# Moving a row-maximum copy from VectorE to ScalarE, and reordering ScalarE's and TensorE's turns, in a two-layer head-pair attention

## The chip, the cores and the metric

The kernel runs on one core of a Trainium2 chip, as one launch. The metric is the device time of that launch in microseconds (us), taken as the median of several runs. TensorE (PE in the rows) multiplies matrices, VectorE (DVE) and ScalarE (ACT) do elementwise work and reductions, GpSimd (POOL) does more elementwise work, and each of them takes its own instructions strictly in the order in which the program gives them. They wait for each other through semaphores.

## What is computed

The reference is a stack of four blocks on x (8 sequences of 256 tokens, 128 features), each a cross-attention to a context (8 x 256 x 96) and then a feed-forward part, both behind a tanh gate:

```
x = x + tanh(g_xattn[n]) * xattn_n(layernorm(x), ctx)
x = x + tanh(g_ffn[n])   * ffn_n(layernorm(x))
```

The change touches the cross-attention of layers 1 and 3 alone. Both have 16 heads of 64 dimensions:

```
q = x @ Wq;  k = ctx @ Wk;  v = ctx @ Wv         # 16 heads of 64
attn = softmax(q @ k.T / 8);  out = attn @ v @ Wo + bo
```

All numbers are float32. The kernel keeps that accuracy with float16 pairs: a tensor is split into a high part (rounded to float16) and a low part (what is left), and a product is the sum of three float16 products.

## The kernel before, in words

`attention_pairs` (L782) is called for layer 1 and again for layer 3. Its work is cut into **halves**: one half is two heads of one sequence (256 queries against 256 keys). A layer has NH = 64 halves; two halves make a **unit** (two heads, two sequences), of which there are 32. Each engine runs a loop over steps i from -3 to 65 that is written out by hand; in step i it works on several halves at different stages:

- TensorE: `scores(i+1)`, twelve matmuls of q and k (L862) and then eight (L870) that subtract the row maxima, whose last one signals `st_ready`; `max_scores(i+2)`, four matmuls of the high parts alone (L883), which the maximum is taken from; `queries_keys(i+3)` (L895 to L900); in even steps `turn` (L946, transposes of a finished unit's output), in odd steps `values` (L910 to L912) and `project` (L958 to L962); then `weighted(i)`, 24 matmuls of probabilities and values (L934 to L938). Between the first and the second head of `weighted(i)` stands `max_rows(i+2)` (L917), one matmul that turns the maxima of half i+2 into rows. It waits for `m_done`.
- VectorE: `normalised(i-1)` (L1042, L1044), `largest(i+2)` (L1051, the maximum over 1024 columns, signals `m_done`), `queries_keys(i+3)` (L1065, the low parts), `turned` (L1072) or `values` (L1079) (low parts again), and last `max_rows(i+2)` (L1059, copies the 128x128 of maxima out of PSUM, signals `r_done`).
- ScalarE: `exps(i+1)` (L991), `queries_keys(i+3)` (L1004, high parts, which VectorE's L1065 waits for), `turned` (L1010) or `values` (L1016), and last `highs(i+1)` (L998, the high part of the probabilities).
- GpSimd: the low part of the probabilities of each half (L847, two instructions), after `highs`.

The wait that gives the order around the change on TensorE is in `scores`: `pe.wait_ge(r_done, i + 1)` stands between the twelve matmuls and the eight. Buffers of maxima (`NM`, `MR`) are two deep, those of q and k four deep.

Of the kernel before, what the change touches and what calls it, by code (L numbers as in the profile page):

```python
# [24 lines left out]
ACT = mybir.ActivationFunctionType  # L25
# [3 lines left out]
P = 128  # L29
# [8 lines left out]
SEQ = 256  # L38
# [743 lines left out]
def attention_pairs(nc, M, layer):  # L782
# [3 lines left out]
    SB, MB, UB, YB, QKB, TVB = 0, 2, 4, 5, 6, 7  # L786
    VW = 66
    ps = M.ps
    (wq_hi, wq_lo), (wk_hi, wk_lo), (wv_hi, wv_lo), (wo_hi, wo_lo) = (M.split[layer][k] for k in "qkvo")

    with ExitStack() as ctx:
# [11 lines left out]
        MR = sb("max_rows", [P, 2, P], F16)  # L803
# [11 lines left out]
        r_ready, r_done = sem("max_rows_ready"), sem("max_rows_done")  # L815
# [6 lines left out]
        def is_half(i):  # L822
            return 0 <= i < NH
# [9 lines left out]
        with nc.Block() as block:  # L833
# [16 lines left out]
            @block.tensor  # L850
            def _(pe):
                def scores(i):
                    pe.wait_ge(qk_done, i + 1)
                    if i >= 1:
                        pe.wait_ge(exp_done, i)
                    s = i % 4
                    for kt in range(2):
                        ks = slice(SEQ + kt * P, SEQ + (kt + 1) * P)
                        for j, (k, q) in enumerate(((QK_hi, QK_hi), (QK_hi, QK_lo), (QK_lo, QK_hi))):
                            for h in range(2):  # L860
                                rows = slice(64 * h, 64 * h + 64)
                                nc.tensor.matmul(ps[:, SB + h, kt * SEQ:(kt + 1) * SEQ], k[rows, s, ks],  # L862
                                                 q[rows, s, 0:SEQ], start=kt + j == 0, stop=False,
                                                 skip_group_check=True)
                    pe.wait_ge(r_done, i + 1)
                    for kt in range(2):
                        for t in range(2):
                            for h in range(2):
                                rows = slice(64 * h, 64 * h + 64)
                                ins = nc.tensor.matmul(ps[:, SB + h, kt * SEQ + t * P:kt * SEQ + (t + 1) * P],  # L870
                                                       M.pick[rows, t, :], MR[rows, i % 2, :],
                                                       start=False, stop=t == 1, skip_group_check=True)
                    ins.then_inc(st_ready, 1)
# [46 lines left out]
                def weighted(i):  # L920
                    u, j = divmod(i, 2)
                    pe.wait_ge(v_done, u + 1)
                    if i >= 1:
                        pe.wait_ge(o_done, i)
                    for h in range(2):
                        if h == 1 and is_half(i + 2):
                            max_rows(i + 2)
                        pe.wait_ge(lo_done, 2 * i + h + 1)
                        for t in range(2):
                            o = ps[:, UB, (2 * t + h) * VW:(2 * t + h) * VW + 65]  # L930
                            for kt in range(2):
                                cols = slice(kt * SEQ + t * P, kt * SEQ + (t + 1) * P)
                                v, vl = V_hi[:, u % 2, 2 * j + kt, h, 0:65], V_lo[:, u % 2, 2 * j + kt, h, :]
                                nc.tensor.matmul(o, p_hi[:, i % 2, h, cols], v, start=h + t + kt == 0, stop=False,  # L934
                                                 skip_group_check=True)
                                nc.tensor.matmul(o[:, 0:64], p_hi[:, i % 2, h, cols], vl, start=False, stop=False,  # L936
                                                 skip_group_check=True)
                                ins = nc.tensor.matmul(o, p_lo[:, i % 2, h, cols], v, start=False, stop=kt == 1,  # L938
                                                       skip_group_check=True)
                    ins.then_inc(av_done, 1)  # L940
# [26 lines left out]
                for i in steps:  # L967
                    if is_half(i + 1):
                        scores(i + 1)
                    if is_half(i + 2):  # L970
                        max_scores(i + 2)
                    if is_half(i + 3):
                        queries_keys(i + 3)
                    if i % 2 == 0 and is_unit(i // 2 - 1):
                        turn(i // 2 - 1)
                    if i % 2 and is_unit((i + 1) // 2):
                        values((i + 1) // 2)
                    if is_half(i + 2) and not is_half(i):
                        max_rows(i + 2)
                    if i % 2 and is_unit((i - 3) // 2):  # L980
                        project((i - 3) // 2)
                    if is_half(i):
                        weighted(i)

            @block.scalar
            def _(act):
                def exps(i):
                    act.wait_ge(st_ready, i + 1)
                    if i >= 2:
                        act.wait_ge(lo_done, 2 * i - 2)  # L990
                    nc.scalar.activation(p[:, i % 2], ps[:, SB:SB + 2, :], ACT.Exp, scale=1.0 / QS  # L991
                                         ).then_inc(exp_done, 1)

                def highs(i):
                    act.wait_ge(exp_done, i + 1)
                    if i >= 2:
                        act.wait_ge(av_done, i - 1)
                    nc.scalar.activation(p_hi[:, i % 2], p[:, i % 2], ACT.Copy).then_inc(hi_done, 1)  # L998

                def queries_keys(i):  # L1000
                    act.wait_ge(qk_ready, i + 1)
                    if i >= 4:
                        act.wait_ge(st_ready, i - 3)
                    nc.scalar.activation(QK_hi[:, i % 4, :], ps[:, QKB, :], ACT.Copy).then_inc(qkhi_done, 1)  # L1004

                def turned(u):
                    act.wait_ge(t_ready, u + 1)
                    if u >= 2:
                        act.wait_ge(y_ready, u - 1)
                    nc.scalar.activation(OT_hi[:, u % 2, :], ps[:, TVB, :], ACT.Copy).then_inc(thi_done, 1)  # L1010

                def values(u):
                    act.wait_ge(v_ready, u + 1)
                    if u >= 2:
                        act.wait_ge(av_done, 2 * u - 2)
                    nc.scalar.activation(V_hi[:, u % 2, :, :, 0:64],  # L1016
                                         ps[:, TVB, :].rearrange("p (k h d) -> p k h d", k=TQ, h=2),
                                         ACT.Copy).then_inc(vhi_done, 1)

                act.wait_ge(set_up, 2)  # L1020
                for i in steps:
                    if is_half(i + 1):
                        exps(i + 1)
                    if is_half(i + 3):
                        queries_keys(i + 3)
                    if i % 2 == 0 and is_unit(i // 2 - 1):
                        turned(i // 2 - 1)
                    if i % 2 and is_unit((i + 1) // 2):
                        values((i + 1) // 2)
                    if is_half(i + 1):  # L1030
                        highs(i + 1)

            @block.vector
            def _(dve):
# [12 lines left out]
                def largest(i):  # L1047
                    dve.wait_ge(m_ready, i + 1)
                    if i >= 2:
# [1 line left out]
                    nc.vector.tensor_reduce(NM[:, i % 2, :].rearrange("p (h r) -> p h r", h=2)[:, :, 0:2],  # L1051
                                            ps[:, MB:MB + 2, :].rearrange("p h (t k) -> p h t k", t=2),
                                            AX.X, ALU.max, negate=True).then_inc(m_done, 1)

                def max_rows(i):
                    dve.wait_ge(r_ready, i + 1)
                    if i >= 2:
                        dve.wait_ge(st_ready, i - 1)
                    nc.vector.tensor_copy(MR[:, i % 2, :], ps[:, MB, 0:P]).then_inc(r_done, 1)  # L1059

                def queries_keys(i):
                    dve.wait_ge(qkhi_done, i + 1)
# [28 lines left out]
                for i in steps:  # L1091
                    if is_half(i - 1):
                        normalised(i - 1)
                    if is_half(i + 2):
                        largest(i + 2)
                    if is_half(i + 3):
                        queries_keys(i + 3)
                    if i % 2 == 0 and is_unit(i // 2 - 1):
                        turned(i // 2 - 1)
                    if i % 2 and is_unit((i + 1) // 2):  # L1100
                        values((i + 1) // 2)
                    if i % 2 and is_unit((i - 3) // 2) and (i - 3) // 2 % NP == NP - 1:
                        add((i - 3) // 2 // NP)
                    if is_half(i + 2):
                        max_rows(i + 2)
        retire(nc, sems)


# [1612 lines left out]
```

## Time and profile before

| | |
|---|---|
| median of 3 runs | 2250.74 us (2248.89 to 2253.11) |
| the profiled execution: its time | 2250.74 us |
| the profiled execution: its span | 2248.8 us (1.9 us lie outside it) |
| TensorE busy over the span | 1827.6 us (81%) |
| VectorE busy | 1592.4 us (71%) |
| ScalarE busy | 1259.9 us (56%) |
| GpSimd busy | 823.7 us (37%) |
| mean granted clock of TensorE | 0.896 of full |
| maxima of the pair layers (L1051) | 128 instructions, from 353.0 us to 2085.6 us |

The shares are means over stages with different limits, so they say little about one loop. The two calls of `attention_pairs` lie at about 350 to 605 us and 1838 to 2098 us of the span; everything else is other layers' work, which the change doesn't touch. Within a call the pattern repeats every two steps, so a window of a few microseconds in the middle stands for nearly all of it.

### The profile page before, as it was taken

How to read it: one execution, taken by the hardware profiler on the slowest of the kernel's cores; microseconds unless marked ns; L12 is line 12 of the kernel's file. 1: busy time of each engine (PE TensorE's matmuls, PEld its weight loads, DVE VectorE, ACT ScalarE, POOL GpSimd, SP SyncE). 2: the span in 40 equal slices, each digit the busy share in tenths (PEclk: the TensorE clock that was granted, in tenths of full speed). 3: DMA queues.
4: the chain of work that ended last, by engine and by line, in shares of the span. 5: the costliest groups of instructions: out<-in, count | busy, mean ns of one | idle time of the engine just before them, and what ended most of it. 6: DMA issues, size and time to landing. Idle time of an engine off the chain costs nothing. (4 is left out here: it accounts for less than half of the span.)

```text
span 2248.8 us, 52727 instructions
## 1 busy us (share of the span) xinstructions
PE 1827.6 (81%) x20185; PEld 1245.7 (55%) x20185; DVE 1592.4 (71%) x3109; ACT 1259.9 (56%) x1647; POOL 823.7 (37%) x775
## 2 busy tenths in 40 slices
PE   1799537999739499999999999999836849999497
PEld 1344326888637245555555555555536728888354
DVE  3667367888754478787777887778534548888598
ACT  2367316777634156666666666666614528778221
POOL 1100005556532333344434343434552335655200
PEclk9779768999869589999999999999957869999699
DMA  5401100000140200000000000000122110000000
GB/s 167 76 7 11 24 0 2 3 3 3 30 128 21 56 6 13 10 9 10 10 12 11 10 10 10 10 13 6 31 84 57 31 40 3 3 3 3 10 15 27
DMA packets 95328, 54.81 MB, mean 24 GB/s; under 512 B 43518, under 2 KB 88809, under 8 KB 94999
## 3 DMA queue, kind: packets, MB, share of 16 engines
q1 hardware_dynamic: 86900, 42.51, 7.8%
q0 software_dynamic: 3584, 6.36, 0.9%
q10 hardware_dynamic: 4610, 2.71, 0.5%
q8 instruction: 162, 2.65, 0.5%
q14 instruction: 72, 0.58, 0.1%
HBM read 30.16 MB, written 13.75 MB: 20 GB/s over the span
## 5 line engine op out<-in xcount | busy, mean ns | idle before, releaser
L1396 POOL TENSOR_TENSOR aw_p_lo<-aw_p,aw_p_hi 128x512 f16<-128x512 f32 x256 | 302.6, 1182 | 494.8 <-ACT aw_p_hi L1347 494.7
L1345 ACT ACTIVATE aw_p<-ps 128x1024 f32<-128x1024 f32 x256 | 262.1, 1024 | 260.0 <-PE ps L1254 260.0
L1432 DVE TENSOR_REDUCE aw_max_part<-ps 128x1 f32<-128x512 f32 x512 | 349.6, 685 | 76.8 <-PE ps L1222 74.3
L847 POOL TENSOR_TENSOR ap_p_lo<-ap_p,ap_p_hi 128x512 f16<-128x512 f32 x256 | 290.7, 1156 | 207.3 <-issue 193.5
L1271 PE MATMUL ps<-ctx_hi_lo,aw_p_hi 128*128 128x194 f16 x2048 | 290.8, 247 | 1.1 <-DVE aw_p_lo L1444 0.7
L1444 DVE TENSOR_TENSOR aw_p_lo<-aw_p,aw_p_hi 128x512 f16<-128x512 f32 x256 | 267.4, 1045 | 22.4 <-ACT aw_p_hi L1347 22.4
L1274 PE MATMUL ps<-ctx_hi_lo,aw_p_lo 128*128 128x97 f16 x2048 | 279.4, 207 | 0.0
L1347 ACT ACTIVATE aw_p_hi<-ps 128x1024 f16<-128x1024 f32 x256 | 260.7, 1018 | 0.0
L1222 PE MATMUL ps<-ctxT_hi,aw_queries 96*128 96x512 f16 x512 | 204.1, 400 | 35.8 <-DVE aw_max_part L1432 35.2
L1274 PEld LDWEIGHTS ps<-ctx_hi_lo,aw_p_lo 128*128 128x128 f16 x2048 | 200.3, 98 | 26.3
L1271 PEld LDWEIGHTS ps<-ctx_hi_lo,aw_p_hi 128*128 128x128 f16 x2048 | 199.8, 98 | 4.6 <-issue 3.7
L1249 PE MATMUL ps<-aw_queries,aw_keys 128*128 128x512 f16 x512 | 194.9, 381 | 0.0
L1250 PE MATMUL ps<-aw_queries,aw_keys 128*128 128x512 f16 x512 | 194.4, 380 | 0.0
L1051 DVE TENSOR_REDUCE ap_neg_max<-ps 128x4 f16<-128x1024 f32 x128 | 156.7, 1224 | 45.5 <-PE ps L883 45.5
L991 ACT ACTIVATE ap_p<-ps 128x1024 f32<-128x1024 f32 x128 | 131.0, 1024 | 95.2 <-PE ps L870 95.2
L998 ACT ACTIVATE ap_p_hi<-ap_p 128x1024 f16<-128x1024 f32 x128 | 134.8, 1053 | 0.0
L463 POOL TENSOR_TENSOR ln_rstd<-ln_var_eps,neg_half 128x8 f32<-128x8 f32 x12 | 20.1, 1674 | 311.0 <-DVE ln_var_eps L445 275.5
L2257 POOL DMA_INDIRECT result_scratch<-sf_y,sf_token_at x64 | 63.7, 995 | 159.0 <-ACT sf_y L2447 144.3
L934 PE MATMUL ps<-ap_v_hi,ap_p_hi 128*128 128x65 f16 x1024 | 113.6, 194 | 4.5 <-POOL ap_p_lo L847 4.3
L1222 PEld LDWEIGHTS ps<-ctxT_hi,aw_queries 96*128 96x128 f16 x512 | 49.7, 97 | 121.6 <-DVE aw_max_part L1432 59.9
L936 PE MATMUL ps<-ap_v_lo,ap_p_hi 128*128 128x64 f16 x1024 | 113.5, 193 | 0.0
L938 PE MATMUL ps<-ap_v_hi,ap_p_lo 128*128 128x65 f16 x1024 | 113.0, 193 | 0.0
(414 smaller groups left out, 4907.6 us busy)
## 6 DMA issues: line engine op xcount, KB each, us to landing
sf_weights_raw<-in_L_w SPq DMA_DIRECT2D x24, 256.0 KB, 3.7
slot_scratch<-at_empty_rows SPq DMA_DIRECT2D x16, 260.0 KB
sf_fetched<-slot_scratch SPq DMA_DIRECT2D x16, 260.0 KB, 2.9
sf_weights_raw<-in_L_w SPq DMA_DIRECT2D x8, 512.0 KB, 3.5
x_norm<-result_scratch SPq DMA_DIRECT2D x8, 256.0 KB, 3.8
aw_queries<-aw_queries SPq DMA_DIRECT2D x32, 64.0 KB, 1.9
aw_queries<-aw_q_lo SPq DMA_DIRECT2D x32, 64.0 KB, 2.0
raw<-in_L_q SPq DMA_DIRECT2D x3, 512.0 KB, 12.3
```

Of the source, the lines that this page charges most:

```text
L847: nc.gpsimd.tensor_tensor(p_lo[:, i % 2, h, :], p[:, i % 2, h, :], p_hi[:, i % 2, h, :], ALU.subtract).then_inc(lo_done, 1)
L1051: nc.vector.tensor_reduce(NM[:, i % 2, :].rearrange("p (h r) -> p h r", h=2)[:, :, 0:2], ps[:, MB:MB + 2, :].rearrange("p h (t k) -> p h t ...
L1222: nc.tensor.matmul(ps[:, bank, :], S1[0:DC, b % 4, t * P:(t + 1) * P], M.ct_hi[0:DC, kb * QB:(kb + 1) * QB], start=True, stop=True).then_i ...
L1249: nc.tensor.matmul(o, K1[:, ks], S1[:, c, :], start=True, stop=False)
L1250: nc.tensor.matmul(o, K2[:, ks], S2[:, c, :], start=False, stop=False)
L1271: nc.tensor.matmul(ps[:, bank, at:at + 2 * VW - 2], p_hi[:, n % 3, cols], M.cv[:, kt, 0:2 * VW - 2], start=kt == 0 and t % 2 == 0, stop=False,
L1274: ins = nc.tensor.matmul(ps[:, bank, at:at + DA], p_lo[:, n % 3, cols], M.cv[:, kt, 0:DA], start=False, stop=kt == NT - 1, skip_group_chec ...
L1345: nc.scalar.activation(p[:, n % 2, :].rearrange("p (b q) -> p b q", b=2), s, ACT.Exp, scale=1.0 / QS).then_inc(p_done, 1)
L1347: nc.scalar.activation(p_hi[:, n % 3, :].rearrange("p (b q) -> p b q", b=2), s, ACT.Exp, scale=1.0 / QS).then_inc(hi_done, 1)
L1396: nc.gpsimd.tensor_tensor(p_lo[:, n % 3, QB:], p[:, n % 2, QB:], p_hi[:, n % 3, QB:], ALU.subtract).then_inc(lo_b, 1)
L1432: nc.vector.tensor_reduce(mpart[:, b % 2, k:k + 1], ps[:, bank, :], AX.X, ALU.max).then_inc(m_done, 1)
L1444: nc.vector.tensor_tensor(p_lo[:, n % 3, 0:QB], p[:, n % 2, 0:QB], p_hi[:, n % 3, 0:QB], ALU.subtract).then_inc(lo_a, 1)
```

## The change

Four edits in `attention_pairs`, for both layers:

1. The copy `max_rows` leaves VectorE's program and becomes an ACTIVATE Copy in ScalarE's, for the same tile and with the same semaphores.
2. ScalarE's order in a step becomes exps(i+1), highs(i+1), max_rows(i+2), queries_keys(i+3), turned or values.
3. TensorE's `max_rows(i+2)` leaves the middle of `weighted(i)` and comes ahead of `project` and `weighted(i)`.
4. In `scores` the wait for `r_done` comes ahead of all twenty matmuls, and the eight matmuls of each key tile follow the six of the same tile.

```
             def _(pe):
                 def scores(i):
+                    pe.wait_ge(r_done, i + 1)
                     pe.wait_ge(qk_done, i + 1)
...
-                                                 q[rows, s, 0:SEQ], start=kt + j == 0, stop=False,
-                                                 skip_group_check=True)
-                    pe.wait_ge(r_done, i + 1)
-                    for kt in range(2):
+                                                 q[rows, s, 0:SEQ], start=j == 0, stop=False, skip_group_check=True)
...
                     for h in range(2):
-                        if h == 1 and is_half(i + 2):
-                            max_rows(i + 2)
                         pe.wait_ge(lo_done, 2 * i + h + 1)
...
-                    if is_half(i + 2) and not is_half(i):
+                    if is_half(i + 2):
                         max_rows(i + 2)
...
+                def max_rows(i):
+                    act.wait_ge(r_ready, i + 1)
+                    if i >= 2:
+                        act.wait_ge(st_ready, i - 1)
+                    nc.scalar.activation(MR[:, i % 2, :], ps[:, MB, 0:P], ACT.Copy).then_inc(r_done, 1)
...
                     if is_half(i + 1):
                         exps(i + 1)
+                        highs(i + 1)
+                    if is_half(i + 2):
+                        max_rows(i + 2)
                     if is_half(i + 3):
                         queries_keys(i + 3)
...
-                    if is_half(i + 1):
-                        highs(i + 1)
...
-                def max_rows(i):
-                    dve.wait_ge(r_ready, i + 1)
-                    if i >= 2:
-                        dve.wait_ge(st_ready, i - 1)
-                    nc.vector.tensor_copy(MR[:, i % 2, :], ps[:, MB, 0:P]).then_inc(r_done, 1)
...
-                    if is_half(i + 2):
-                        max_rows(i + 2)
```

## Rows read from the trace of the kernel before

**Rows 1.** Busy time by engine, middle of both calls; PEclk 1.00 is full clock.

```profile
core 0: us, PE busy (x) PEld busy (x) DVE busy (x) ACT busy (x) POOL busy (x), PEclk, DMA share, GB/s
366.00:596.00 230.00, 222.84 (x4126) 189.85 (x4123) 197.95 (x363) 183.20 (x240) 135.53 (x120) 1.00 0.01 3
1850.00:2080.00 230.00, 221.97 (x4096) 188.72 (x4095) 197.13 (x361) 183.09 (x240) 136.26 (x120) 1.00 0.01 3
```

**Rows 2.** Waits, 366 to 596 us: waiting <- releaser: us, times, longest.

```profile
ACT ap_p L991 <- PE ps L870: 44.7, 60, 1.1
PEld ps L870 <- DVE ap_max_rows L1059: 16.1, 33, 0.5
PE ps L870 <- DVE ap_max_rows L1059: 6.7, 29, 0.2
```

**Rows 3.** Timeline of TensorE: start us, length us, engine, line, instruction.

```profile
503.77 0.22 PE L958 MATMUL ps<-wo_hi,ap_o_turned_hi 128*128 128x128 f16 x1
...
504.80 0.22 PE L917 MATMUL ps<-ident,ap_neg_max 128*128 128x128 f16 x1
...
505.31 0.28 PE L862 MATMUL ps<-ap_qk_hi 64*128 64x256 f16 x2
...
505.98 0.39 PE L870 MATMUL ps<-ap_max_rows,pick 64*128 64x128 f16 x8
...
507.18 0.60 PE L946 MATMUL ps<-ident,ap_o 128*128 128x128 f32 x4
507.62 0.19 PE L934 MATMUL ps<-ap_v_hi,ap_p_hi 128*128 128x65 f16 x1
...
508.50 0.28 PE L862 MATMUL ps<-ap_qk_hi 64*128 64x256 f16 x2
...
509.05 0.27 PE L862 MATMUL ps<-ap_qk_hi,ap_qk_lo 64*128 64x256 f16 x2
509.56 0.40 PE L870 MATMUL ps<-ap_max_rows,pick 64*128 64x128 f16 x8 [0.23 <-DVE ap_max_rows L1059]
```

**Rows 4.** Timeline of ScalarE, an even step.

```profile
506.41 1.02 ACT L991 ACTIVATE ap_p<-ps 128x1024 f32<-128x1024 f32 x1 [0.90 <-PE ps L870]
507.38 0.60 ACT L1004 ACTIVATE ap_qk_hi<-ps 128x512 f16<-128x512 f32 x1
507.88 0.59 ACT L1010 ACTIVATE ap_o_turned_hi<-ps 128x512 f16<-128x512 f32 x1
508.35 1.06 ACT L998 ACTIVATE ap_p_hi<-ap_p 128x1024 f16<-128x1024 f32 x1
510.00 1.02 ACT L991 ACTIVATE ap_p<-ps 128x1024 f32<-128x1024 f32 x1 [0.58 <-PE ps L870]
```

**Rows 5.** Timeline of VectorE, the same step.

```profile
505.42 0.18 DVE L1042 RECIPROCAL ap_rden<-ps 128x4 f32<-128x4 f32 x1
505.63 0.42 DVE L1044 TENSOR_TENSOR ap_o<-ps,ap_rden 128x256 f32<-128x256 f32 x1
506.62 1.22 DVE L1051 TENSOR_REDUCE ap_neg_max<-ps 128x4 f16<-128x1024 f32 x1 [0.57 <-PE ps L883]
508.01 0.69 DVE L1065 TENSOR_TENSOR ap_qk_lo<-ps,ap_qk_hi 128x512 f16<-128x512 f32 x1 [0.16 <-ACT ap_qk_hi L1004]
508.62 0.68 DVE L1072 TENSOR_TENSOR ap_o_turned_lo<-ps,ap_o_turned_hi 128x512 f16<-128x512 f32 x1
509.22 0.28 DVE L1059 CAST ap_max_rows<-ps 128x128 f16<-128x128 f32 x1
509.42 0.17 DVE L1042 RECIPROCAL ap_rden<-ps 128x4 f32<-128x4 f32 x1
```

**Rows 6.** Timeline of GpSimd, the same step.

```profile
509.54 2.27 POOL L847 TENSOR_TENSOR ap_p_lo<-ap_p,ap_p_hi 128x512 f16<-128x512 f32 x2 [1.63 <-issue]
```

**Rows 7.** Groups by line: an ACTIVATE of 128 columns elsewhere in the kernel.

```profile
L2447 ACT ACTIVATE sf_y<-ps,sf_share_at 128x128 f32<-128x128 f32 x64 | 18.1, 366 | 32.7 <-PE ps L2365 32.6
```

**Rows 8.** Busy time as in rows 1, in two stretches of other stages.

```profile
1790.00:1800.00 10.00, 7.20 (x81) 6.37 (x79) 5.22 (x8) 5.14 (x12) 3.84 (x4) 0.83 0.08 24
2160.00:2170.00 10.00, 8.58 (x81) 5.22 (x82) 9.57 (x32) 1.88 (x4) 0.16 (x1) 1.00 0.06 18
```

## The prediction

> **What bounds the loop now.** I read first the busy time in the middle of the two calls of `attention_pairs`, since the page's shares are means over all stages. Both calls look alike: in 230 us TensorE is busy 222 to 223 us, VectorE 197 to 198, ScalarE 183, GpSimd 136, and the granted clock is 1.00 (its 2.4 GHz level) throughout [rows 1]. The reader is to see that TensorE carries the loop and that VectorE has only 14% to spare. The waits show 60 exps in 230 us, so one step costs 3.83 us and a pair of steps 7.67 us; they also show TensorE's one real stall, the subtraction of the maxima (L870) waiting for VectorE's copy (L1059) [rows 2]. The timelines place it. Even steps go from exp to exp in 3.59 us (506.41 to 510.00) [rows 4], so odd ones take 4.08. The last of the twelve score matmuls starts at 509.05, the next would go 0.11 later, and L870 starts at 509.56 [rows 3], just behind the copy's end at 509.50 [rows 5]: a stall of 0.40 us. After the other step there is none (505.98 follows its scores at once). So the stall is 0.40 us in each pair, 64 pairs in two layers, 26 us in all. That is the most that curing it can give.
>
> **Why VectorE keeps up now.** Its order in a step is normalise, maximum, low parts of q and k, low parts of the output or values, copy [rows 5]. The low parts need ScalarE's high parts (L1004), which come straight after the exp, 0.97 us behind its start [rows 4]. They are ready almost when the maximum ends: VectorE waits 0.16 us for them, and otherwise only 0.17 to 0.57 us for the scores of the maximum. Nothing in this depends on L917 of the same step.
>
> **The change, part by part.**
>
> *The copy leaves VectorE.* 0.28 us long, but its successor starts 0.20 us behind it [rows 5]: 0.20 us less per step on VectorE.
>
> *The copy on ScalarE.* This form isn't in the trace. ScalarE's 1024 columns take 1.02 us and 512 take 0.60 [rows 4], 0.82 ns a column, so 128 make 0.28 us. The nearest row with 128 columns has 0.366 us, with a scale read from a tile [rows 7]; that is the upper bound. Below, 0.18, if only 0.1 of it shows behind its neighbour. Successors start 0.05 to 0.10 before an ACTIVATE's end [rows 4], so it delays what follows by 0.20. I take 0.28 long and 0.20 of delay. ScalarE's load rises from 3.05 us a step to 3.25, below what I find the step to be.
>
> *highs moves ahead.* GpSimd's low parts can start some 1 us earlier. GpSimd works 2.27 us in a step and idles 1.63 [rows 6], and TensorE hardly waits for it in the middle of a call, so this gives nothing but perhaps 0.3 us at each layer's end. Its price is on ScalarE: `highs` takes 1.06 us, and with the copy it now stands ahead of the high parts of q and k.
>
> *scores reordered.* The same twenty matmuls: 0. But the wait for the copy now stands ahead of all of them, so the 0.67 us of twelve matmuls (505.31 to 505.98 [rows 3]) no longer cover it. What covers it is `weighted`, which L917 now precedes. Copy's end plus wake-up is 0.33 + 0.28 + 0.06 = 0.67 us after L917's start, and `scores` comes 0.88 us after it even in an even step (507.62 to 508.50, old L917 included [rows 3]). Free, with 0.2 us to spare; where `highs` holds the copy up by 0.18 us (below), 0.03 are left, so a longer copy would show here.
>
> *L917 ahead of weighted.* This decides. TensorE now waits for the maximum with `project`, `weighted` and the next `scores` queued behind. And the copy, hence ScalarE's q and k high parts, waits for L917. That closes a loop that was open before. From the start of L917, start to start:
>
> - to the copy: matmul 0.22 and 0.04 to wake ScalarE (L870 ends at 509.96, exp at 510.00 [rows 3, 4]), and up to 0.1 for the weights of a matmul that has just waited: 0.33
> - copy to q and k high: 0.20
> - high to low on VectorE: 0.63 (507.38 to 508.01 [rows 4, 5])
> - low to output or value low: 0.61
> - that to the reciprocal: 0.60, where now the copy follows (508.62 to 509.22)
> - reciprocal to maximum: 0.21 (505.42 to 505.63), then 0.42 less 0.08 of overlap: 0.55
> - maximum to the next L917: 1.22, and 0.06 as from copy to L870: 1.28 [rows 3, 5]
>
> Sum 4.20 us a step against 3.83. VectorE idles 1.2 us in it, from the maximum's end to the q and k low parts, where it idled 0.16.
>
> Is anything longer? TensorE: the next maximum can start 1.31 us after `scores` (505.31 to 506.62 [rows 3, 5]), and `scores` starts 0.9 us (even) or 1.56 us (odd, 503.77 to 505.31 [rows 3]) after L917. The maximum starts 2.92 us after L917 in the loop, so in an odd step the two (1.56 + 1.31 = 2.87) just meet. ScalarE: after an odd step the exp starts 1.56 + 1.10 = 2.66 us behind L917 (505.31 to 506.41 is the 1.10), and exp and `highs` hold the copy until 1.02 + 0.03 + 1.06 less an overlap of 0.06 = 2.05 us later, so 4.71, where the loop would have it at 4.20 + 0.33 = 4.53. After an even step it binds not. A pair so costs 4.71 + (4.20 - 0.33) = 8.58 us against 7.67: 0.91 more.
>
> *The sum.* About 61 of a layer's 63 exp-to-exp distances have the whole loop, 60 pairs in two layers (the first and the last steps lack parts of it): 60 x 0.91 = 55 us. Against the profiled execution's own time, 2250.74 us (span 2248.8 and 1.9 outside), which is also the median of the runs: 2250.7 + 55 = 2305.7, say 2305. Bounds of the unseen: with the shorter copy and no lead for the weights the loop is 4.10 and the pair 4.71 + 3.77 = 8.48, +49 us; with the 0.366 us copy and 0.1 more on the wake-ups 4.40, then no longer bound by `highs`, 8.80, +68 us. With some microseconds for the ends, the likeliest case's own range is 2290 to 2325.
>
> **Rivals.**
>
> *The stall goes and nothing takes its place (faster).* L870 never waits, and L917 finds its maximum ready. The time would be 2250.7 - 26 = 2225. For it: the copy leaves the engine that was late with it. Against it: TensorE reaches L917 after 2.31 us from `scores` in an even step (505.31 to 507.62), 2.54 in an odd one (4.08 less 1.54) [rows 3], and the maximum, even undisturbed, ends at 1.31 + 1.22 + 0.06 = 2.59. It decides from the point where the loop is under 3.83 us, 0.37 less than I sum. Chance 0.07.
>
> *The two cancel.* The wait at L917 costs only the 0.28 us of an even step (2.59 less 2.31) and at most 0.05 of an odd one, 0.33 against the 0.40 saved: 2246 to 2252. It needs VectorE never late with the maximum, so a loop near 3.8 too. 0.05.
>
> *The granted clock falls.* TensorE would be idle 1.2 us in each pair. Two stretches of other stages show the granted clock beside such gaps: 0.83 where TensorE idled 2.8 of 10 us, so a third of the time at the 1.2 GHz level, and 1.00 where it idled 1.4 of 10 us [rows 8]. The new loop's gaps are nearer the second's. If it went like the first, the pair's 7.27 us of matmuls would take 14.5 at the low level: a third of the time at 14.5 and two thirds at 8.58 make 9.9 us a pair, 60 x 2.2 = +135 us, 2386. 0.05.
> The Trainium skill, "TensorE: Matmul & The Clock Gate", section "A second HAM failure mode: psum-queue depth-cycling", says that brief idling between groups of matmuls, coming again in every iteration, can make the clock swing. By that rule it is this rival's time that comes; the second row of rows 8, a loop with a gap in every round, does not bear it out.
>
> **How the numbers follow.** Main case 0.83, the others as given. Its own range grown towards both sides for hand-offs that the trace can't show in this order gives 2265 to 2340, some 8 in 10; below lie the two mild cases, above the clock. A difference of 0.2%, 4.5 us, is about what a measurement of this kernel can tell from none. Faster: 0.08 (the first rival, and a little of the second). Same: 0.04. Slower: 0.88.
>
> **What would show it.** Right: L917 waits for L1051 in nearly every step, about 0.3 us in even and 0.9 in odd ones, and L870 no more; VectorE's L1065 waits about 1.2 us for L1004 instead of 0.16; 230 us in a call's middle hold some 107 GpSimd low parts, not 120; VectorE under 80% busy, the clock still 1.00. Wrong: L917 without waits or L1065's wait still under 0.5 us (then the loop isn't closed), a copy on ScalarE far from 0.28 us, or a clock under 0.95.

## The result, and the profile after

The changed kernel takes 2306.94 us (median of 4 runs, 2303.5 to 2310.02) against 2251.65 us before (4 runs, 2248.89 to 2253.11): 1.0247 times as long, 95% interval 1.0228 to 1.0265. The profiled execution has a span of 2303.2 us, 54.4 more than before's 2248.8. The forecast was 2305 us, range 2265 to 2340.

Where the time went shows in the groups of the exps in each call, the changed kernel first, then the kernel before (count, lengths in ns, first to last start in us):

```profile
L987 ACT ACTIVATE ap_p<-ps x64: 1024/1024/1027, 356.6 to 623.2; 128x1024 f32<-128x1024 f32 x64
L987 ACT ACTIVATE ap_p<-ps x64: 1024/1024/1027, 1874.5 to 2141.6; 128x1024 f32<-128x1024 f32 x64
```

```profile
L991 ACT ACTIVATE ap_p<-ps x64: 1023/1024/1025, 356.9 to 598.4; 128x1024 f32<-128x1024 f32 x64
L991 ACT ACTIVATE ap_p<-ps x64: 1023/1024/1025, 1846.8 to 2088.8; 128x1024 f32<-128x1024 f32 x64
```

The 63 distances between exps take 266.6 and 267.1 us where they took 241.5 and 242.0: 50.2 us more in the two calls. The other 4.2 us lie outside, nearly all in stages that are the same in both kernels (from the last exp of layer 1 to the first of layer 3, 1251.3 us against 1248.4; from the last exp to the end, 161.6 against 160.0). They are not the change's doing: the span without the exp distances is 1765.3 us before and 1769.5 here, but 1765.4 when the changed kernel was profiled again (below), and it varies from 1758.5 to 1770.0 over all the kernels below. The sum of the exp distances, before 483.5 and after 533.7 us, is used below for each experiment, since it leaves out what varies elsewhere.

The middle of the first call, busy time per engine, as in [rows 1]:

```profile
366.00:596.00 230.00, 206.75 (x3717) 173.07 (x3714) 161.85 (x273) 177.93 (x272) 123.76 (x109) 1.00 0.01 2
```

TensorE falls from 222.84 to 206.75 us, VectorE from 197.95 to 161.85, GpSimd's low parts from 120 to 109. No engine is fuller than before, and the clock is still 1.00: the added time is all waits. The waits of the same stretch, to be read against [rows 2]:

```profile
DVE ap_qk_lo L1062 <- ACT ap_qk_hi L1006: 66.1, 54, 1.4
...
PEld ps L915 <- DVE ap_neg_max L1054: 33.9, 54, 0.9
PE ps L915 <- DVE ap_neg_max L1054: 20.1, 31, 0.7
```

L870's wait for the copy is gone. In its place VectorE waits 66.1 us in 54 steps for the q and k high parts, 1.22 us each, and TensorE at L915 (the matmul of the maxima, L917 before) for the maximum. The timelines of one pair of steps close the loop (the lines have moved: L863, L868, L881 and L915 here are L862, L870, L883 and L917 before). TensorE:

```profile
518.53 0.23 PE L915 MATMUL ps<-ident,ap_neg_max 128*128 128x128 f16 x1 [0.71 <-DVE ap_neg_max L1054]
...
520.09 0.28 PE L863 MATMUL ps<-ap_qk_hi 64*128 64x256 f16 x2
...
522.68 0.23 PE L915 MATMUL ps<-ident,ap_neg_max 128*128 128x128 f16 x1
...
527.00 0.23 PE L915 MATMUL ps<-ident,ap_neg_max 128*128 128x128 f16 x1 [0.71 <-DVE ap_neg_max L1054]
```

ScalarE:

```profile
518.80 0.28 ACT L1000 ACTIVATE ap_max_rows<-ps 128x128 f16<-128x128 f32 x1 [0.47 <-PE ps L915]
518.97 0.59 ACT L1006 ACTIVATE ap_qk_hi<-ps 128x512 f16<-128x512 f32 x1
...
521.18 1.02 ACT L987 ACTIVATE ap_p<-ps 128x1024 f32<-128x1024 f32 x1 [1.13 <-PE ps L868]
522.24 1.06 ACT L994 ACTIVATE ap_p_hi<-ap_p 128x1024 f16<-128x1024 f32 x1
523.20 0.26 ACT L1000 ACTIVATE ap_max_rows<-ps 128x128 f16<-128x128 f32 x1
523.36 0.59 ACT L1006 ACTIVATE ap_qk_hi<-ps 128x512 f16<-128x512 f32 x1
...
524.69 1.02 ACT L987 ACTIVATE ap_p<-ps 128x1024 f32<-128x1024 f32 x1 [0.25 <-PE ps L868]
...
527.27 0.28 ACT L1000 ACTIVATE ap_max_rows<-ps 128x128 f16<-128x128 f32 x1 [0.47 <-PE ps L915]
```

VectorE:

```profile
519.60 0.69 DVE L1062 TENSOR_TENSOR ap_qk_lo<-ps,ap_qk_hi 128x512 f16<-128x512 f32 x1 [1.12 <-ACT ap_qk_hi L1006]
520.21 0.68 DVE L1076 TENSOR_TENSOR ap_v_lo<-ps,ap_v_hi 128x512 f16<-128x512 f32 x1
520.80 0.17 DVE L1045 RECIPROCAL ap_rden<-ps 128x4 f32<-128x4 f32 x1
521.01 0.42 DVE L1047 TENSOR_TENSOR ap_o<-ps,ap_rden 128x256 f32<-128x256 f32 x1
521.40 1.23 DVE L1054 TENSOR_REDUCE ap_neg_max<-ps 128x4 f16<-128x1024 f32 x1
523.98 0.69 DVE L1062 TENSOR_TENSOR ap_qk_lo<-ps,ap_qk_hi 128x512 f16<-128x512 f32 x1 [1.35 <-ACT ap_qk_hi L1006]
524.59 0.68 DVE L1069 TENSOR_TENSOR ap_o_turned_lo<-ps,ap_o_turned_hi 128x512 f16<-128x512 f32 x1
525.18 0.17 DVE L1045 RECIPROCAL ap_rden<-ps 128x4 f32<-128x4 f32 x1
...
525.73 1.22 DVE L1054 TENSOR_REDUCE ap_neg_max<-ps 128x4 f16<-128x1024 f32 x1
```

The reader can walk it: matmul of the maxima 518.53, copy 518.80, q and k high 518.97, q and k low 519.60, value low 520.21, reciprocal 520.80, maximum 521.40, ended at 522.63, next matmul of the maxima 522.68. Each is on the heels of the one before it, on three engines.

This walk shows the loop, but it is not the chain that sets the pair's time. The matmul at 522.68 ends at 522.91, and its copy starts only at 523.20: ScalarE is still in `highs`, which began at 522.24 because the exp came only at 521.18. So the step just walked has about 0.25 us to spare. What binds runs from the matmul of the maxima (518.53) down TensorE's own queue to the scores (520.09), then exp (521.18), `highs` (522.24) and the copy (523.20), 4.67 us; and from that copy round the loop, q and k high 523.36, low 523.98, output low 524.59, reciprocal 525.18, maximum 525.73, matmul 527.00, 3.80 us. Together they are the steady pair of 8.47 us (518.80 to 527.27 for the copy) against 7.67.

### The profile page after: what moved, and what is told of

Its sections match the earlier page's. It is cut to its first block and busy times, and to the rows that moved or that the text cites. A ratio compares the mean times of both kernels' runs of the same rounds, so it can differ in the third digit from the quotient of the medians.

```text
span 2303.2 us, 52729 instructions
## 1 busy us (share of the span) xinstructions
PE 1837.0 (80%) x20185; PEld 1249.8 (54%) x20185; DVE 1553.0 (67%) x2981; ACT 1289.3 (56%) x1775; POOL 824.6 (36%) x775
## 5 line engine op out<-in xcount | busy, mean ns | idle before, releaser
L1062 DVE TENSOR_TENSOR ap_qk_lo<-ps,ap_qk_hi 128x512 f16<-128x512 f32 x128 | 88.6, 692 | 162.7 <-ACT ap_qk_hi L1006 162.7
L930 PE MATMUL ps<-ap_v_hi,ap_p_hi 128*128 128x65 f16 x1024 | 106.5, 195 | 0.0
L932 PE MATMUL ps<-ap_v_lo,ap_p_hi 128*128 128x64 f16 x1024 | 106.4, 193 | 0.0
```

## The experiments

Each was compared with the kernel before on the same chip; "exp distances" is the sum told above, "pair" the steady time of two steps on the timeline. The first four were measured together.

**The loop cut at ScalarE's order** (the changed kernel, with the q and k high parts back ahead of copy and `highs`):

```
                     if is_half(i + 1):
                         exps(i + 1)
-                        highs(i + 1)
-                    if is_half(i + 2):
-                        max_rows(i + 2)
                     if is_half(i + 3):
                         queries_keys(i + 3)
...
+                    if is_half(i + 2):
+                        max_rows(i + 2)
+                    if is_half(i + 1):
+                        highs(i + 1)
```

> The changed kernel, but ScalarE's order in a step is exps, queries_keys, turned or values, then the copy of the maxima, then highs: the q and k high parts no longer stand behind the copy, all else as changed. Theory (a loop L917, copy, q and k high, two low parts, normalise, maximum, closed through ScalarE's order): it is open again. An even step then is limited by the wait of the matmul of the maxima for the maximum (1.31 + 1.28 = 2.59 us after scores start, then 0.9 to the next scores: 3.49), an odd one 2.59 + 1.56 = 4.15, a pair 7.64 against 8.47: about 2250 us, VectorE waiting under 0.3 us a step for q and k high. Rival (TensorE's matmul of the maxima ahead of weighted, with its wait, is what costs): still 2290 to 2307.

Measured: 2254.03 us, 1.0021 times before (1.0003 to 1.0039); exp distances 483.5 us, the same as before; pair 7.65. All of the loss is gone though TensorE still has its new order. Its waits show what is left of either:

```profile
PEld ps L915 <- DVE ap_neg_max L1055: 11.4, 31, 0.7
DVE ap_qk_lo L1063 <- ACT ap_qk_hi L1006: 9.6, 59, 0.2
```

VectorE waits 0.16 us a step for the high parts, as before the change. The matmul of the maxima waits about once in a pair, in the even steps. This run puts both `highs` and the copy back behind the q and k high parts, so it doesn't tell which of the two costs.

**Only `highs` moved** (the kernel before, `highs(i + 1)` right behind `exps(i + 1)`, nothing else):

```
                     if is_half(i + 1):
                         exps(i + 1)
+                        highs(i + 1)
...
-                    if is_half(i + 1):
-                        highs(i + 1)
```

> The kernel before with one edit: highs stands right behind exps on ScalarE; the copy stays on VectorE and TensorE's order is that of before. Theory: what hurts is whatever stands ahead of the q and k high parts. From the exp: highs 1.05, q and k high 2.02, low 2.65, next low 3.26, copy 3.86 to 4.14, L870 4.20, next exp 4.64 us. Both steps 4.64, a pair 9.28 against 7.67: about 2349 us, slower than the whole change. Rival (only the early matmul of the maxima closes the loop, highs is harmless): 2245 to 2255.

Measured: 2344.76 us, 1.043 times (1.0397 to 1.0462), slower than the whole change; exp distances 582.6 us; pair 9.22. With the copy still last on VectorE, the delay of the high parts reaches TensorE by it:

```profile
DVE ap_qk_lo L1064 <- ACT ap_qk_hi L1004: 59.3, 50, 1.2
PEld ps L870 <- DVE ap_max_rows L1058: 56.8, 50, 1.5
```

So the early `highs` closes a loop of its own, without the matmul of the maxima (exp, `highs`, high parts, two low parts, copy, L870, exp). In the changed kernel the copy no longer stands behind the low parts, so this loop is not the one found there.

**Only the copy moved** (the kernel before, the copy as the last of ScalarE's step):

```
ScalarE:
                     if is_half(i + 1):
                         highs(i + 1)
+                    if is_half(i + 2):
+                        max_rows(i + 2)
VectorE:
-                    if is_half(i + 2):
-                        max_rows(i + 2)
```

> The kernel before with one edit: the copy of the maxima goes from VectorE to the end of ScalarE's step, behind highs; TensorE's order is that of before. Theory: nothing stands ahead of the q and k high parts, so no loop. In an even step the copy runs from 2.92 to 3.19 us after the exp, where VectorE's ended at 3.09: the next exp is 3.69 us on instead of 3.59, odd steps stay at 4.08. A pair 7.77: about 2257 us. Rival (the copy's place on ScalarE in itself costs, by its load): 2270 or more. Rival (relieving VectorE gains): 2225 to 2240.

Measured: 2254.77 us, 1.0028 times (1.0011 to 1.0045); exp distances 488.0 us, 4.5 more than before; pair 7.76. The copy on ScalarE costs hardly anything in itself, and gains nothing here: it ends as late as VectorE's did, so L870 still waits for it (18.1 us in 31 steps).

**TensorE's program as before** (the changed kernel, with `max_rows(i + 2)` back inside `weighted(i)` and the wait for `r_done` back between the matmuls of `scores`):

```
                     for h in range(2):
+                        if h == 1 and is_half(i + 2):
+                            max_rows(i + 2)
...
-                    if is_half(i + 2):
+                    if is_half(i + 2) and not is_half(i):
                         max_rows(i + 2)
```

> The changed kernel with TensorE's program as before: the matmul of the maxima inside weighted, the wait for the copy between the twelve and the eight matmuls of scores. ScalarE and VectorE as changed. Theory: the loop over ScalarE and VectorE stays (4.09 us a step as measured in the changed kernel), only its stretching in even steps by highs and a late scores goes, since scores now follows 0.52 us behind that matmul in either step: a pair 8.18 against 8.47, about 2289 us. Rival (TensorE's reorder is the whole cost): 2250 to 2260. Rival (an earlier matmul was a help, as the copy depends on it): 2330 or more.

Measured: 2286.85 us, 1.0183 times (1.0145 to 1.022); exp distances 521.1 us; pair 8.25. Of the 50.2 us, 37.6 stay with TensorE's old order, 12.6 come from its new one. VectorE still waits 1.2 us a step for the high parts, but the matmul of the maxima (L917 here) waits in only half of the steps:

```profile
DVE ap_qk_lo L1066 <- ACT ap_qk_hi L1010: 64.1, 55, 1.3
...
PEld ps L895 <- DVE ap_qk_lo L1066: 16.5, 55, 0.5
...
PEld ps L917 <- DVE ap_neg_max L1058: 6.5, 28, 0.2
```

In the even step (4.08 us) the loop closes as in the changed kernel. In the odd one (4.18 us) L917 waits for nothing that the profile names, and the loop closes elsewhere: the q and k low parts release TensorE's next `queries_keys` (L895), and L917 comes behind that in TensorE's own queue. The part from L917 by copy and high parts to the low parts is in both.

**The copy where it fits** (the kernel before, TensorE untouched, ScalarE's order by parity). This tests the other half of the working, that the stall of 0.40 us could be had:

```
ScalarE, behind turned / values:
+                    if i % 2 == 0 and is_half(i + 2):
+                        max_rows(i + 2)
                     if is_half(i + 1):
                         highs(i + 1)
+                    if i % 2 and is_half(i + 2):
+                        max_rows(i + 2)
VectorE:
-                    if is_half(i + 2):
-                        max_rows(i + 2)
```

> The kernel before with the copy of the maxima on ScalarE, in even steps behind turned and ahead of highs, in odd steps behind highs; TensorE as before. Theory: nothing stands ahead of the q and k high parts, the copy ends 2.23 us after the exp in even steps (the eight matmuls can go 2.76 after it) and 3.38 in odd ones (3.65), and highs is early enough for GpSimd: low parts done 5.58 and 5.60 us after the exp, wanted at 5.64 and 5.67. The stall of 0.40 us in an even step goes: a pair 7.28 against 7.67, about 2225 us, faster than both kernels. Rival (VectorE or ScalarE, both within 0.1 us of the even step's 3.19, becomes the bound): 2235 to 2250.

Measured: 2227.36 us, 0.9911 times (0.9894 to 0.9929), 20.7 us under the kernel before beside it (2248.04) and so faster than both kernels; exp distances 459.1 us, 24.4 less than before; pair 7.27. One pair on ScalarE:

```profile
511.43 1.02 ACT L991 ACTIVATE ap_p<-ps 128x1024 f32<-128x1024 f32 x1 [0.73 <-PE ps L870]
512.40 0.60 ACT L1010 ACTIVATE ap_qk_hi<-ps 128x512 f16<-128x512 f32 x1
512.90 0.59 ACT L1016 ACTIVATE ap_o_turned_hi<-ps 128x512 f16<-128x512 f32 x1
513.37 0.28 ACT L1004 ACTIVATE ap_max_rows<-ps 128x128 f16<-128x128 f32 x1
513.53 1.07 ACT L998 ACTIVATE ap_p_hi<-ap_p 128x1024 f16<-128x1024 f32 x1
514.61 1.02 ACT L991 ACTIVATE ap_p<-ps 128x1024 f32<-128x1024 f32 x1
```

The even step takes 3.18 us (511.43 to 514.61) instead of 3.59, with the high parts still 0.97 us behind the exp.

**The copy ahead of `highs` in both steps** (as the last, without the parity):

```
+                    if is_half(i + 2):
+                        max_rows(i + 2)
                     if is_half(i + 1):
                         highs(i + 1)
```

> As copy_parity, but the copy ahead of highs in both steps. Theory: the stall for the copy goes here too, but in odd steps the copy waits for its matmul inside weighted and holds highs until 2.92 us after the exp; GpSimd is then done at 6.38, and weighted of the next step wants it at 5.66: 0.77 us of stall in TensorE at L934 waiting for L847. A pair 8.05: about 2273 us. Rival (GpSimd has time to spare, as it idles 1.6 us a step): 2225 to 2235.

Measured: 2264.28 us, 1.0074 times (1.0054 to 1.0093); exp distances 500.0 us; pair 7.97. The new wait is where it was expected:

```profile
PEld ps L934 <- POOL ap_p_lo L847: 16.7, 28, 0.6
ACT ap_max_rows L1004 <- PE ps L917: 14.3, 29, 0.5
```

Once in a pair ScalarE waits for the matmul inside `weighted`, `highs` is late, and TensorE then waits 0.6 us for GpSimd. GpSimd's idle time doesn't help once its input is late.

**The wait in `scores` back in the middle** (the changed kernel, the twelve matmuls ahead of the wait, as before):

```
-                    pe.wait_ge(r_done, i + 1)
                     pe.wait_ge(qk_done, i + 1)
...
+                    pe.wait_ge(r_done, i + 1)
+                    for kt in range(2):
                         for t in range(2):
```

> The changed kernel with scores as before: the wait for the copy between the twelve and the eight matmuls. Theory: the copy is there before scores starts in either step (by 0.04 us in even ones), so nothing: within 3 us of the changed kernel, about 2306 us. Rival (the wait ahead of all twenty uncovers 0.67 us a step): 2270 or less.

Measured: 2300.82 us, 1.0229 times (1.0207 to 1.0251), 6 us under the changed kernel as it was measured in another comparison, which left open whether that was real. So both were run again side by side:

> The changed kernel once more, so that the two kernels beside it are compared with it on one chip. All theories: 1.0247 times the kernel before, 2300 to 2310 us.

> The changed kernel with the wait for the copy between the twelve and the eight matmuls of scores, once more beside the changed kernel. Theory: no difference, within 3 us of it, since its steady pairs of steps cost the same. Rival (the 6 us between the two in different comparisons were real, from the wait ahead of all twenty): 4 to 8 us less.

Measured: 2304.16 us for the changed kernel (1.0234, 1.0211 to 1.0257), 2301.92 for this (1.0222, 1.0201 to 1.0242); exp distances 534.1 and 533.5 us. No difference that these runs can tell: the edit is free. This kernel differs from the one with TensorE's program as before (521.1 us) in the place of the matmul of the maxima alone, so that place costs 12.4 us.

**The copy's cost doubled** (the changed kernel). A first form, for which there is no time, wrote the same tile twice on ScalarE with no semaphore between the two writes:

```
+                    nc.scalar.activation(MR[:, i % 2, :], ps[:, MB, 0:P], ACT.Copy)
                     nc.scalar.activation(MR[:, i % 2, :], ps[:, MB, 0:P], ACT.Copy).then_inc(r_done, 1)
```

> The changed kernel with the copy of the maxima on ScalarE done twice (the second only repeats the first). Theory: 0.17 us more between L917 and the q and k high parts. It counts once in a pair: in odd steps ScalarE's exp and highs hold the next copy until 4.67 us after L917 anyway, which absorbs it. 60 x 0.17 = 10 us more than the changed kernel: about 2317 us. Rival (both steps are bound by the loop alone): 20 us more, 2327. Rival (ScalarE's time is not on the path): no more, 2307.

The form that was measured writes a spare tile first:

```
+        spare = sb("spare", [P, 2, P], F16)
...
+                    nc.scalar.activation(spare[:, i % 2, :], ps[:, MB, 0:P], ACT.Copy)
                     nc.scalar.activation(MR[:, i % 2, :], ps[:, MB, 0:P], ACT.Copy).then_inc(r_done, 1)
```

> The changed kernel with a second, spare copy of the maxima on ScalarE ahead of the real one, into a tile that nothing reads. Theory: 0.17 us more between L917 and the q and k high parts, counted once in a pair, since in even steps exp and highs hold the copy anyway and only its own later end counts, while the odd step's 0.17 is absorbed by that hold. 60 x 0.17 = 10 us more than the changed kernel, about 2317 us. Rival (both steps bound by the loop alone): 20 us more. Rival (ScalarE's time is not on the path): none.

Measured: 2315.79 us (2310.33 to 2318.43), 11.6 more than the changed kernel beside it; exp distances 545.4 us, 11.3 more; pair 8.64, 0.17 more. Between the starts of the first copies:

```profile
532.64 0.28 ACT L1001 ACTIVATE ap_spare<-ps 128x128 f16<-128x128 f32 x1 [0.53 <-PE ps L916]
532.82 0.27 ACT L1002 ACTIVATE ap_max_rows<-ps 128x128 f16<-128x128 f32 x1
...
537.04 0.26 ACT L1001 ACTIVATE ap_spare<-ps 128x128 f16<-128x128 f32 x1
```

lie 4.40 us, as in the changed kernel (518.80 to 523.20), where exp and `highs` hold the second; the other step of the pair has the whole 0.17. The pair is limited by the loop in one step and by exp and `highs` in the other, as the sum had it.

## Why the prediction came out right, and where it was off

- **Sign and mechanism.** The loop from the matmul of the maxima by ScalarE's copy and high parts to VectorE's low parts and the next maximum is in the timelines link by link, and reordering ScalarE alone takes away the whole loss.
- **The pair: 8.58 us predicted, 8.47 measured.** The prediction added 4.71 us (matmul of the maxima, by exp and `highs`, to the next copy) and 4.20 - 0.33 = 3.87 us (from that copy to the next matmul). The timelines have 4.67 and 3.80. The largest term of the difference is the copy's delay of what follows, 0.20 predicted and 0.16 at 523.20; each other link is within 0.03. The copy itself took 0.28 us as reckoned from the columns. The prediction's low bound for the pair was 8.48, so the loop came out at the lower edge of what was called likely.
- **A term that was off and cost nothing.** Matmul to copy was put at 0.33 us and measured 0.27 (the lead for the weights isn't there), but it drops out of the pair. The loop of 4.20 us by itself would be 0.27 + 0.17 + 0.63 + 0.61 + 0.59 + 0.55 + 1.27 = 4.09, with the last two links from the other step; yet neither step is bound by it alone. The first takes 4.15 us (518.53 to 522.68), since the maximum at 521.40 starts 0.60 behind the reciprocal instead of 0.55: the odd step's `scores`, that were said to just meet it, come 0.06 later.
- **The sum.** 55 us predicted for the two calls, 50.2 measured there. 60 pairs at 0.80 instead of 0.91 us are 48 instead of 55. The other 2 us were left out. About 1 of them is `add`, which VectorE does once in 16 steps in the middle of the loop: with it a pair of exps takes 9.08 us instead of 8.47 (498.87 to 507.95), of which the next pair gives 0.20 back, while before it took 7.90 instead of 7.67. The rest lies in the first and last steps of the calls. That the total came within 2 us of 2305 is luck in part: it owes some 4 us to the stages outside the calls, which the change does not touch, and the changed kernel measured again is 53.0 us above the kernel before instead of 55.3.
- **Edits costed at nothing.** The wait ahead of all twenty matmuls: nothing, shown by the pair of kernels side by side. The copy on ScalarE in itself: 4.5 us more of exp distances (0.09 a pair), close to free but no gain.
- **TensorE's order.** The prediction called L917 ahead of `weighted` the edit that decides. That was put too strongly. The hand-offs from L917 to the low parts close a loop with TensorE's old order as well, which then costs 37.6 of the 50.2 us, and it is gone with the new one when ScalarE's order is restored. What decides is what stands ahead of the q and k high parts on ScalarE; TensorE's new order adds 12.6 us. The stalls at L915 were forecast at 0.3 us in even and 0.9 in odd steps; on L915's weight load the profile names 0.35 (522.68) and 0.88 us (518.53).
- **The signs.** L915 waits in all 54 steps of the stretch, VectorE waits 1.22 us a step for the high parts (1.2 forecast), GpSimd has 109 low parts (some 107 forecast), and VectorE is 70% busy.
- **The clock.** It is 1.00 in the middle of both calls, though TensorE stalls twice in each pair. The second call of the changed kernel:

```profile
1900.00:2130.00 230.00, 207.01 (x3726) 173.63 (x3726) 161.95 (x274) 177.62 (x271) 122.87 (x108) 1.00 0.01 3
```

The rule in the Trainium skill ("TensorE: Matmul & The Clock Gate", "A second HAM failure mode: psum-queue depth-cycling") that repeated short idling can make the clock swing did not come true in this loop.
- **The rivals.** The gain of 26 us was there to be had: the order by parity has 24.4 us of it in the exp distances (20.7 in the medians). It needs the copy on ScalarE, but nothing new ahead of the high parts, and `highs` early enough for GpSimd in the odd steps.

What stays open: no run has the copy alone, without `highs`, ahead of the q and k high parts, so how the loss divides between the two is not shown. `highs` alone was moved only with the copy still on VectorE, where it closes another loop.

## What to carry to other kernels

When engines take their instructions in order, ask of each instruction that moves forward what it now stands ahead of, and follow that to the other engines until it comes back to itself: the links of that circle, added start to start, are the least time of a step, however idle the engines are. Moving a small copy to the less busy engine was nearly free and useless by itself; with TensorE's order as before, ScalarE's order alone decided whether the kernel lost 1.8% or 0.7%, stayed within 0.3%, or gained 0.9%. Here the first slot behind the exp belonged to the result with the longest chain behind it, the q and k high parts, and not to the longest instruction. And when a loop is found, look for slack in it: of the two steps here only one had the loop on the path, and the other was held by exp and `highs`.

## What the runs showed of the hardware

Little that was unexpected. A 128x128 copy out of PSUM on ScalarE took 0.28 us behind a wait and 0.26 directly behind another ACTIVATE, and the next ACTIVATE started 0.16 to 0.17 us after its start. A matmul that had just waited 0.71 us for its semaphore took 0.23 us instead of 0.22 and woke ScalarE within 0.04, so by these rows such a wait carried no extra cost beyond its length. With only `highs` moved, TensorE's matmuls stood idle before L870 in all 50 steps of the stretch from 366 to 596 us, up to 1.3 us at a time and 42.9 us in all, and were busy for 187.13 of the 230 us; the granted clock was still 1.00.
